# All weight sums on VectorE, and the second norms of the later row tiles moved forward

## What was changed

`sum3` and `sum4` move from GpSimd to VectorE. All four sums are issued in the order in which the products need them: `sum3` and `sum4` of a pair after its first four products, `sum1` and `sum2` of the next pair behind the later products. `sum3` of the first pair is no longer made in `sums_first`. The later half's plan moves: all squares and the RMS factor at position 0, the tiles three positions (one item) earlier, both transposes and the tile sums of a tile at its position 10. The item loop also takes from the plan between the two halves of an item (`item1(k + 1)` and `item2(k)`). The first raw weights are loaded one item earlier.

```diff
@@ -748,11 +748,11 @@
 
             def sum3(n, m):
                 b = block(n, m, 1, 0)
-                t_ws[(3, n, m)] = pool.tick(lambda En: En.tensor_tensor(b, block(n, m, 1, 1), b, ALU.subtract),
+                t_ws[(3, n, m)] = dve.tick(lambda En: En.tensor_tensor(b, block(n, m, 1, 1), b, ALU.subtract),
                                             t_raw[(n, m, 1)], t_ws[(1, n, m)])
 
             def sum4(n, m, *toks):
-                t_ws[(4, n, m)] = pool.tick(lambda En: En.tensor_tensor(w4[m], block(n, m, 0, 1), w2[m], ALU.subtract),
+                t_ws[(4, n, m)] = dve.tick(lambda En: En.tensor_tensor(w4[m], block(n, m, 0, 1), w2[m], ALU.subtract),
                                             t_raw[(n, m, 0)], t_ws[(2, n, m)], p_done.get((4, n - 1, m)), *toks)
 
             def sums_first():
@@ -760,8 +760,6 @@
                 for m in range(2):
                     sum1(0, m)
                     sum2(0, m)
-                for m in range(2):
-                    sum3(0, m)
 
             def rows_g(hf, banks, eng):
 
@@ -792,9 +790,9 @@
                     if hf == 0:
                         at(0, lambda j=j: squares(j, 2, 14, 16, t_A[0]))
                     else:
-                        at(i // 2, lambda j=j: squares(j, 0, 0, 8, t_A[1]))
-                at(2 - (hf == 0), mean, *newton(q, m, 4, t_rq, eng))
-                at(4, ratio)
+                        at(0, lambda j=j: squares(j, 0, 0, 8, t_A[1]))
+                at(1 if hf == 0 else 0, mean, *newton(q, m, 4, t_rq, eng))
+                at(4 if hf == 0 else 0, ratio)
 
 
 
@@ -875,17 +873,17 @@
                         at(p0, lambda j=j: squares(j, 1, 8, 16, t_A[1]))
                 else:
                     for i, j in enumerate(js):
-                        p0 = 6 + 6 * i
+                        p0 = 3 + 6 * i
                         for c in range(4):
                             at(p0 + (0, 0, 2, 2)[c], lambda j=j, c=c: summed(j, c))
                             at(p0 + (3, 3, 4, 4)[c], lambda j=j, c=c: stats(j, c))
                         at(p0 + 5, lambda j=j: root(j, 1)())
                         at(p0 + 8, lambda j=j: x1n(j))
-                        x1T_of(j, (p0 + 10, p0 + 12))
-                        if j == NT - 1:
-                            at(p0 + 12, sums_first if not safe else (lambda: None))
+                        if j == NT - 1 and not safe:
+                            at(p0 + 9, sums_first)
+                        x1T_of(j, (p0 + 10, p0 + 10))
                         for f in sum_tile(j):
-                            at(p0 + 12, f)
+                            at(p0 + 10, f)
                 return sorted(plan, key=lambda e: e[0])
 
             def slow_attention(late, sums):
@@ -1051,11 +1049,13 @@
             for k in range(NE):
                 if k + 1 < NE:
                     item1(k + 1)
+                while side and side[0][0] <= 3 * k - 2:
+                    side.pop(0)[1]()
                 item2(k)
                 while side and side[0][0] <= 3 * k:
                     side.pop(0)[1]()
                 load_item(k + 3)
-                if k == NE - 4:
+                if k == NE - 5:
                     for m in range(2):
                         for i in range(2):
                             load_raw(0, m, i, t_rows[0])
@@ -1076,7 +1076,7 @@
             sg_free = [None] * 4
             x_done = t_x1n[5:] + t_spill[5:]
             act.wait(*x_done)
-            dve.wait(*x_done)
+            dve.wait(*x_done, nsfree[0], nsfree[1])
             sdt = fv(O_WR, 2048)
             t_sd = s_sd.dma(sp, sdt, sd_d, t_gend)
 
@@ -1095,13 +1095,13 @@
                 early = n < NE
                 if early:
                     order = ((6, 0), (5, 0), (6, 1), (5, 1), (7, 0), (3, 0), (7, 1), (3, 1), (4, 0), (4, 1))
-                    ahead = {(6, 1): [(sum1, 0)], (5, 1): [(sum1, 1)], (7, 0): [(sum2, 0)], (3, 0): [(sum2, 1)]}
+                    now = {(6, 0): [(sum3, 0)], (5, 0): [(sum3, 1)], (6, 1): [(sum4, 0)], (5, 1): [(sum4, 1)]}
+                    ahead = {(7, 0): [(sum1, 0)], (3, 0): [(sum1, 1), (sum2, 0)], (4, 0): [(sum2, 1)]}
                 else:
                     order = ((1, 0), (1, 1), (5, 0), (5, 1), (6, 0), (6, 1), (2, 0), (7, 0), (2, 1), (7, 1),
                              (3, 0), (4, 0), (3, 1), (4, 1))
-                    ahead = {(5, 1): [(sum1, 0), (sum1, 1)], (6, 1): [(sum2, 0), (sum2, 1)]}
-                for m in range(2):
-                    sum4(n, m, *([nsfree[0], nsfree[1]] if n == 0 else []))
+                    now = {(1, 0): [(sum3, 0)], (1, 1): [(sum3, 1)], (5, 0): [(sum4, 0)], (5, 1): [(sum4, 1)]}
+                    ahead = {(6, 0): [(sum1, 0)], (6, 1): [(sum1, 1)], (2, 0): [(sum2, 0)], (4, 0): [(sum2, 1)]}
                 sgt = [None] * 4
 
                 def add(b, m, i, other, *toks):
@@ -1184,12 +1184,11 @@
                             x_free[(m, 2)] = ended(m, 1, 0, 2, xw[m][2], t)
                         else:
                             bank_free[b] = [ended(m, 0, 1, 3, bank(b), t)]
+                    for f, mm in now.get((p, m), ()):
+                        f(n, mm)
                     if n + 1 < NP:
                         for f, mm in ahead.get((p, m), ()):
                             f(n + 1, mm)
-                if n + 1 < NP:
-                    for m in range(2):
-                        sum3(n + 1, m)
                 for m in range(2):
                     for i in range(2):
                         raw_free[raw_of(n, m, i)] = [p_done.get((2, n, m)), t_ws[(4, n, m)]] if i == 0 else \
```

## What the kernel has to compute

```python
x = x + attn(layernorm(x))       # 16 heads of 128 over 1024 stored patterns, RMS norms inside
x = x + ffn(layernorm(x))        # the layernorm here is the "second norm"

def ffn(x):                      # HIDDEN = 2048, INTER = 8192, int8 weights
    gate = silu((x @ w_gate) * s_gate)
    up = (x @ w_up) * s_up
    return ((gate * up) @ w_down) * s_down
```

## Where the time went without the edit

| | |
|---|---|
| median of 3 runs | 1526.24 us (lowest 1526.12, highest 1671.3) |
| profiled execution, its time / its span | 1525.7 us / 1524.1 us |
| TensorE busy | 1482.2 us (97%) |
| VectorE busy | 751.3 us (49%) |
| ScalarE busy | 409.2 us (27%) |
| GpSimd busy | 487.8 us (32%) |
| chain that ended last: TensorE's share | 96% |
| span of the eight cores | 1521.3 to 1524.1 us |

### Its profile

One profiled execution on the slowest core, in us unless ns is written; L12 is line 12 of the kernel. 1 busy time (PEld: TensorE's weight loads), 2 busy tenths in 40 slices (PEclk: granted clock), 3 DMA queues, 4 the chain that ended last, 5 costly groups with the idle time before them and its releaser, 6 DMA issues.

```text
span 1524.1 us, 22099 instructions; the slowest of 8 cores (1521.3 to 1524.1 us)
## 1 busy us (share of the span) xinstructions
PE 1482.2 (97%) x7883; PEld 713.3 (47%) x7883; DVE 751.3 (49%) x1045; ACT 409.2 (27%) x582; POOL 487.8 (32%) x552
## 2 busy tenths in 40 slices
PE   4999999999699999999999999999999999999997
PEld 3555566544244444444444444444444444444443
DVE  4454366278789998867666666664101102002002
ACT  5667657645011111122222222222000001001000
POOL 4223144111566666635444443542100000000000
PEclk9999999999899999999999999999999999999999
DMA  8976565567433443321322222231753523425311
GB/s 187 183 140 120 139 153 153 173 238 242 152 132 132 156 165 139 132 97 70 111 70 97 83 84 97 70 111 55 237 191 103 160 84 124 139 69 140 123 42 57
DMA packets 63860, 196.24 MB, mean 129 GB/s; under 512 B 6912, under 2 KB 14592, under 8 KB 60416
## 3 DMA queue, kind: packets, MB, share of 16 engines
q0 software_dynamic: 38592, 135.94, 30.3%
q1 hardware_dynamic: 20400, 50.41, 10.0%
q10 hardware_dynamic: 4752, 8.40, 2.3%
HBM read 133.51 MB, written 24.12 MB: 103 GB/s over the span
## 4 chain that ended last, share of the span: by engine, by line
PE 96%; DVE 2%; DMA 1%; issue 1%; POOL 0%; ACT 0%; DVEq 0%; SPq 0%; ACTq 0%; POOLq 0%
PE PS L1013 50%; PE PS L1271 29%; PE PS L565 7%; PE PS L646 4%; PE PS L602 4%; PE PS L367 1%; DMA arena<-x 1%; DVE arena L734 1%; PE PS L534 1%; DMA arena<-wg 0%; PE PS L527 0%; DVE arena L741 0%; DVE bns_s L312 0%; POOL arena L358 0%; PE PS L586 0%
## 5 line engine op out<-in xcount | busy, mean ns | idle before, releaser
L1013 PE MATMUL PS<-arena 128*128 128x512 f16 x3584 | 777.1, 380 | 12.7 <-DVE arena L734 12.2
L1013 PEld LDWEIGHTS PS<-arena 128*128 128x128 f16 x3584 | 350.6, 98 | 436.0 <-issue 16.7
L1271 PE MATMUL PS<-arena 128*128 128x512 bf16 x2048 | 442.2, 379 | 0.0
L1271 PEld LDWEIGHTS PS<-arena 128*128 128x128 bf16 x2048 | 200.4, 98 | 241.6
L1110 DVE TENSOR_TENSOR arena<-PS,arena 128x512 f32<-128x512 f32 x248 | 167.9, 685 | 124.1 <-PE PS L1013 120.3
L1257 DVE TENSOR_TENSOR arena<-PS,arena 128x512 f32<-128x512 f32 (+1 forms) x33 | 22.3, 675 | 392.8 <-PE PS L1271 392.3
L751 POOL TENSOR_TENSOR arena<-arena 128x1024 f16<-128x1024 f16 x64 | 142.7, 2230 | 136.1 <-DVE arena L741 136.1
L1134 DVE SCALAR_TENSOR_TENSOR arena<-arena,cols_s 128x512 bf16<-128x512 f32 x96 | 165.6, 1725 | 22.0 <-DVE arena L1110 17.0
L1124 ACT ACTIVATE arena<-arena,cols_s 128x512 bf16<-128x512 f32 x96 | 69.3, 722 | 361.5 <-DVE arena L1110 361.5
L99 POOL DMA_DIRECT2D arena<-wd x64 | 33.9, 532 | 386.7 <-PE PS L1271 355.6
L755 POOL TENSOR_TENSOR arena<-arena 128x1024 f16<-128x1024 f16 x64 | 140.9, 2224 | 11.8 <-DVE arena L1110 10.8
(11 more groups left out here) (103 smaller groups left out, 632.9 us busy)
## 6 DMA issues: line engine op xcount, KB each, us to landing
arena<-wg POOLq DMA_DIRECT2D x78, 512.0 KB, 3.7
arena<-wu POOLq DMA_DIRECT2D x78, 512.0 KB, 4.3
arena<-wd POOLq DMA_DIRECT2D x64, 512.0 KB, 3.5
arena<-x SPq DMA_DIRECT2D x16, 1024.0 KB, 7.7
arena<-winT POOLq DMA_DIRECT2D x31, 512.0 KB, 7.5
x1sp<-arena SPq DMA_DIRECT2D x8, 1024.0 KB, 5.5
arena<-x1sp ACTq DMA_DIRECT2D x32, 256.0 KB, 9.3
out<-arena SPq DMA_DIRECT2D x31, 256.0 KB, 6.9
```

Source lines behind the costliest of these rows:

```text
L1013: f = lambda En, hc=hc: En.matmul(bank(b), w[:, hc * 128:(hc + 1) * 128], x[:, hc, :], start=(first and hc == 0), stop=(last and hc == 7), ...
L1271: return lambda En: En.matmul(bank(j), fuse[ic][:, j * 128:(j + 1) * 128], wdb[(q * 16 + g) % 8][:, c * 512:(c + 1) * 512], start=(g == 0 ...
```

## Measured

Faster: a run takes 0.75% less time than it did.

The changed kernel took 1514.48 us (median of 4 runs, 1513.98 to 1514.63), the kernel before 1526.24 us (1526.12 to 1526.55). The ratio is 0.9925, 95% interval 0.9912 to 0.9937: 11.8 us faster, within 2%. The forecast was 1516 us, range 1511 to 1522.

A forecast was written before the change was run, and what follows sets the result against it. The prediction took TensorE, 97% busy, to bound the kernel, with only the hole before the first pair to win: 1526.2 - 14.4 + 4 of stalls = 1515.8 us. Predicted 1516 us, range 1511 to 1522.

The forecast's parts named there:

- The hole closes and the clock comes back: Before the first pair: TensorE's 12.2 us wait and 2.2 us of lower clock after it both go, at most 14.4 us.
- Where the gain comes from: Before the first pair: eight products instead of two behind the last transposes, and no GpSimd sum beside the four tile sums.
- I estimate stalls of 4 us in all: Before the last transposes and for banks that VectorE frees late: TensorE stalls giving back 4 us in all.
- VectorE end the last tile 2 to 3 us sooner: Before the last transposes: VectorE starts the tiles some 4 to 5 us sooner, may end the last 2 to 3 sooner.
- No gain in the pairs: In the pairs: VectorE takes four more sums but is no longer slowed by GpSimd, counted as 0.
- the added sums would make VectorE late in each early pair: In the 14 early pairs: VectorE pushed past TensorE, a bank 1 us late in each, giving 1530 us; no chance given.

## Looking back

### Why the prediction was right, and which term was mis-sized

**The main cause.** Before, TensorE stood still for 12.2 us between its last item and the first pair, because VectorE's last four tile sums (the sums of transposed rows that the first pair reads) took 10.54 us in place of 3.08 and started only when the last item was nearly done. Both long ones ended 0.57 us after a weight sum of GpSimd. With all of GpSimd's sums moved to VectorE in their new order, but the tiles' old plan, the tile sums took 3.07 us, the wait fell to 2.8 us and the kernel took 1515.44 us, against 1526.24 before and 1514.48 after the whole change. So taking GpSimd's sums from beside the tile sums gives 10.8 of the 11.8 us. With four instructions alone on VectorE (the first pair's, still ahead of the tile sums) it was already 1518.14 us.

**The hole closes and the clock comes back: right.** The forecast counted 12.2 us of wait and, from 15 matmuls (it calls them products; a product is eight of them) in 5.46 us, 2.2 us of lower clock behind it. After the change no wait for the tile sums was left, and the granted clock there was 1.00. From the first pair to the end the slowest core took 1127.6 us in place of 1129.4, 1.8 us less; by the medians of the eight cores it was 1.9.

**Where the gain comes from: not told apart.** The forecast named both the missing GpSimd sums and the earlier transposes, and did not say how they share. The shares do not add up. The earlier plan alone, with the sums still on GpSimd, gave 1523.85 and 1524.26 us, 2.2 us less than before: the first pair's `sum3` then waits in GpSimd's queue for weights, and holds back the load of item 13's weights behind it until 378.74 us (366.23 after the whole change), for which TensorE waits 4.82 us. With the plan and only four sums moved, the kernel took 1514.69 us, as after. So the moved sums alone give 10.8 us (1526.24 - 1515.44), and the plan 1.0 us on top of them (1515.44 - 1514.48). This 1.0 us is less than the ratios resolve (0.992, interval 0.9901 to 0.9938, and 0.9925, 0.9912 to 0.9937); what speaks for it is that the wait of 2.8 us, seen on every core with the old plan, is gone with the new one.

**"I estimate stalls of 4 us in all": the term that was mis-sized.** The forecast let the stalls ahead of the last transposes, and for banks, cost 4 us. On the slowest cores the items ended at 385.6 us after the change and at 382.5 (378.90 + 3.62) before it, and they started 0.3 us later in the profile of after, so 2.7 us were given back. By the medians of the eight cores it was 3.4 us, since before the change the slowest core had waited longest in its items. So the term was 0.6 to 1.3 us too large. The forecast of 1516 was 1.5 us above the measured 1514.48, and this term is part of it, but the interval of the ratio reaches from 1512.8 to 1516.6 us and holds the forecast: what is left of the difference is not clear of the noise.

The forecast named the right limit. It let VectorE end the last tile 2 to 3 us sooner, and the last norm began 4.1 us sooner on core 0 (371.07 to 367.00) and 3.8 us on core 1. The last transposes begin 0.15 us after that norm on seven of eight cores, so VectorE's chain of tiles does set them. The forecast did not foresee that the same delay could stand under another name: on the slowest core the three waits that are seen are 0.56 and 0.71 us for a flag test and 1.29 us for item 12's weights, 2.6 us together, and none for the norm. With the flag test moved one item ahead the two waits for it went, the norm came 1.1 us sooner too, and the stretch of the items got 1.1 us shorter on six of the eight cores. The time was 1514.01 us, a difference within the spread of the runs, and on two cores new waits took most or all of it back. So about 1 us per core of what was given back was a matter of order; how much of the rest needs less work on VectorE stays open.

**No gain in the pairs: right.** In the 100 us of the pairs that were looked at, TensorE was busy 100.00 us before and after, with 465 matmuls in each. VectorE took 128 more sums and was still busy 88.8 us less over the span (751.3 to 662.5), since its instructions with two SBUF inputs got faster (1725 to 751 ns, 1243 to 687 ns). None of that reached the end. The forecast had feared that the added sums would make VectorE late in each early pair, which would have given 1530 us. This did not occur: VectorE's share of that stretch fell from 89.74 to 80.20%. The plan with four moved sums, 1514.69 us, leaves the other 124 on GpSimd and is as fast.

### What to carry to other kernels

Before work is moved off an engine, look for the single place where its instructions stand beside ones that TensorE waits for: here 4 of the 128 moved instructions gave 8.1 of the 11.8 us, and with the earlier plan all of them. The sign to look for is a short instruction that takes several times its usual time in one place and ends just after another engine's. Work on an engine that also issues loads must not wait for late data, because every load behind it in the queue waits too; an earlier schedule can turn a harmless wait into that one.

### What the runs showed of the hardware beyond what was expected

- One VectorE instruction that takes 0.69 us alone was held for 6.25 us, through two GpSimd sums of 2.1 us each in a row, and ended 0.57 us after them, on all eight cores alike. It had begun 1.45 us before the first of these sums. Beside GpSimd's issuing of loads alone, 142 such instructions took 0.67 to 0.69 us. Why it did not end before the sums began is open.
- A short hole can cost nearly the same clock as a long one, or none. After 2.8 us of idle TensorE the granted clock of one core was 0.71 and 0.72 in the next two stretches of 3 us, a mix of its levels of 1.2 and 2.4 GHz, and 1.5 us were lost; after 12.2 us it was 2.2 us. But on three of the eight cores the same 2.8 us had a granted clock of 1.00 behind them. With four sums moved the hole was 4.0 us on every core, and from 375 to 405 us the granted clock was 1.00 on one, 0.94 on three and 0.89 on four. After the wait of 1.29 us in the kernel after it was 1.00 in the 40 us around. The Trainium skill, TensorE: Matmul & The Clock Gate, section "What's actually happening", says that the clock has these two levels only and falls when TensorE has been idle. The traces agree on the two levels and on a fall that comes only behind an idle stretch; on which cores it comes, they do not explain.
- Relieving VectorE by 88.8 us and GpSimd by 284.3 us (487.8 to 203.5) in the span gave nothing that can be measured beyond what the first pair's four sums gave (1514.69 us with the plan and these four, 1514.48 with all 128).
